# A graph attention layer: order of the row groups, place of w_lo, order of the first loads and of den

## The edit

It does four things. The second output group takes its rows from row group 5 of x, not 3, so that its dot products are formed at pairs 10 to 12 of the normalising loop and not at 6 to 8 (the host orders adj's tiles in the same way). `w_lo` is formed by GpSimd behind the low half of pair 13 and not by VectorE behind pair 9. `wst`, the columns of W for the score vectors, is the first load of SyncE's queue, and the first block pair of x the first of ScalarE's. On TensorE den comes before both halves of the last products with W, not between them.

```diff
-    TURN = 2
+    ORDER = [2, 5, 0, 1, 3, 4, 6, 7]
...
     def rows_of(g):
-        return (g + TURN) % NG
+        return ORDER[g]
...
-            for q in range(XS // 2):
+            sp.dma_start(wst[:, :, :].rearrange("p c f -> p (c f)"), wsat).then_inc(wst_in, 16)
+            for q in range(1, XS // 2):
                 load_x(sp, q)
...
                 rest_16(q)
                 if q % 2 == 0 and q // 2 + 2 < len(BATCH):
                     to_rstd(q // 2 + 2)
+                if q == 13:
+                    pool.wait_ge(whi_done, 1)
+                    pool.tensor_tensor(w_lo[:, :, :], wraw[:, :, :], w_hi[:, :, :].bitcast(F32), ALU.subtract).then_inc(wlo_done, 1)
...
         def _(act):
+            load_x(act, 0)
             act.dma_start(acol[:, :], a_cols).then_inc(wst_in, 16)
-            act.dma_start(wst[:, :, :].rearrange("p c f -> p (c f)"), wsat).then_inc(wst_in, 16)
...
-                    g, t = (q - XN) // 2 - TURN, (q - XN) % 2
-                    if 0 <= g < EARLY:
+                    g, t = ORDER.index((q - XN) // 2), (q - XN) % 2
+                    if g < EARLY:
                         act.wait_ge(own_done, own_dots(g) + 2 * GB + GB * t)
...
-                    t = q - 2 * (TURN + g)
+                    t = q - 2 * rows_of(g)
...
                 dots_r(q)
-                if q == 9:
-                    dve.wait_ge(whi_done, 1)
-                    dve.tensor_tensor(w_lo[:, :, :], wraw[:, :, :], w_hi[:, :, :].bitcast(F32), ALU.subtract).then_inc(wlo_done, 1)
...
                 pe.wait_ge(z_out, 2 * GB * NG)
-                pe.wait_ge(slo_done, 2 * k + 1)
-                for ib in range(GB):
-                    times_w(last_ps(ib), ib, slice(0, D), (0,))
                 pe.wait_ge(merge_done, NG)
                 for b in range(GB):
                     mm = pe.matmul(e_ps[:, 0, 2 * b:2 * b + 2], etot[:, b * P:(b + 1) * P], ones[:, :], start=True, stop=True)
                 mm.then_inc(den_mm, 1)
+                pe.wait_ge(slo_done, 2 * k + 1)
+                for ib in range(GB):
+                    times_w(last_ps(ib), ib, slice(0, D), (0,))
                 pe.wait_ge(slo_done, 2 * k + 2)
...
-    adjt = np.roll(adjt, -2, axis=0).reshape(-1, P, 2 * GW)
+    adjt = adjt[[2, 5, 0, 1, 3, 4, 6, 7]].reshape(-1, P, 2 * GW)
```

## What the kernel has to compute

```python
h = maximum(layernorm(x), 0)                      # normalised rows
attn_a = sigmoid(concat([adj @ h, h]) @ Wa.T + ba)
attn_b = sigmoid(concat([adj @ h, h]) @ Wb.T + bb)
hw = h @ W_sa
scores = (hw @ a_sa[:256])[:, None] + (hw @ a_sa[256:])[None, :]
e = where(adj != 0, exp(-leaky_relu(scores, 0.01)), 0)
x_a = (e / (e.sum(axis=1, keepdims=True) + 1e-5)) @ hw
x_b = adj @ (h @ W_gcnb) + b_gcnb
out = x + sigmoid(attn_a * x_a + attn_b * x_b)
```

## Where the time went without the edit

| | |
|---|---|
| time, median of 3 runs | 664.98 us (663.88 to 665.54) |
| profiled execution: time, span | 665.55 us, 663.7 us |
| TensorE matmul (PE) busy | 642.5 us, 97% |
| weight load (PEld) busy | 438.5 us, 66% |
| VectorE (DVE) busy | 518.6 us, 78% |
| ScalarE (ACT) busy | 396.1 us, 60% |
| GpSimd (POOL) busy | 385.8 us, 58% |
| HBM traffic | 153.84 MB, mean 232 GB/s |

### Profiler output for the unedited kernel

One profiled execution on the slowest core, in us unless ns is written; L12 is line 12 of the kernel. 1 busy time (PEld: TensorE's weight loads), 2 busy tenths in 40 slices (PEclk: granted clock), 3 DMA queues, 4 the chain that ended last, 5 costly groups with the idle time before them and its releaser, 6 DMA issues.

```text
span 663.7 us, 9034 instructions
## 1 busy us (share of the span) xinstructions
PE 642.5 (97%) x3016; PEld 438.5 (66%) x3016; DVE 518.6 (78%) x927; ACT 396.1 (60%) x599; POOL 385.8 (58%) x203
## 2 busy tenths in 40 slices
PE   6979989999999999999999999999999999999996
PEld 3323666767677666667667677677666676766785
DVE  6798989677986786857777599897976888666694
ACT  5567856566664665545656477564854656554663
POOL 4556556474675546635465456975576447544494
PEclk9999989999999999999999999999999999999999
DMA  9997836675577757866587655965587666876340
GB/s 328 405 403 270 333 123 207 228 232 194 170 293 260 225 183 239 323 199 210 197 257 270 215 163 188 355 230 174 186 307 268 198 212 216 261 243 193 123 158 33
DMA packets 45838, 153.84 MB, mean 232 GB/s; under 512 B 6240, under 2 KB 6880, under 8 KB 45792
## 3 DMA queue, kind: packets, MB, share of 16 engines
q1 hardware_dynamic: 23472, 82.20, 36.0%
q10 hardware_dynamic: 22320, 71.07, 31.9%
HBM read 149.03 MB, written 4.21 MB: 231 GB/s over the span
## 4 chain that ended last, share of the span: by engine, by line
PE 90%; DVE 5%; POOL 2%; DMA 2%; ACT 1%; issue 1%; ACTq 0%; DVEq 0%; POOLq 0%
PE attn_ps L824 17%; PE attn_ps L826 17%; PE attn_ps L825 17%; PE conv_ps L807 14%; PE conv_ps L808 14%; PE post_ps L850 2%; PE post_ps L852 2%; PE post_ps L851 2%; DVE junk L607 2%; DMA xin<-in_x 2%; DVE stats L590 1%; PE post_ps L894 1%; PE attn_ps L807 1%; DVE x_lo L613 1%; PE attn_ps L808 1%
## 5 line engine op out<-in xcount | busy, mean ns | idle before, releaser
L388 POOL TENSOR_TENSOR esum<-esum,g_all 128x1024 f32<-128x1024 f32 x120 | 296.1, 2468 | 230.6 <-DVE g_lo L650 228.7
L650 DVE TENSOR_TENSOR g_lo<-g_all,g_hi 128x1024 fp32r<-128x1024 f32 x128 | 204.5, 1598 | 72.0 <-ACT g_hi L471 71.6
L471 ACT ACTIVATE g_hi<-g_all 128x1024 fp32r<-128x1024 f32 x128 | 135.1, 1056 | 154.6 <-PE attn_ps L826 152.6
L824 PE MATMUL attn_ps<-g_hi,x_hi 128*128 128x512 f32 x508 | 204.5, 403 | 3.3 <-DVE g_lo L650 1.8
L826 PE MATMUL attn_ps<-g_lo,x_hi 128*128 128x512 f32 x508 | 198.9, 392 | 0.0
L825 PE MATMUL attn_ps<-g_hi,x_lo 128*128 128x512 f32 x508 | 198.6, 391 | 0.0
L640 DVE SCALAR_TENSOR_TENSOR g_all<-e_ps,cap,raw 128x512 f32<-128x512 f32 x256 | 179.0, 740 | 11.2 <-ACT e_ps L464 10.7
L464 ACT ACTIVATE e_ps<-lbc,nr 128x512 f32<-128x512 f32 x256 | 166.7, 680 | 28.0 <-DVE g_all L640 17.8
L807 PE MATMUL conv_ps<-raw,xh 128*128 128x512 bf16 x424 | 164.8, 389 | 0.0
L808 PE MATMUL conv_ps<-raw,xl 128*128 128x512 bf16 x424 | 164.1, 387 | 0.0
L824 PEld LDWEIGHTS attn_ps<-g_hi,x_hi 128*128 128x128 f32 x508 | 95.7, 188 | 24.5 <-DVE g_lo L650 2.3
(11 more groups left out here) (93 smaller groups left out, 505.0 us busy)
## 6 DMA issues: line engine op xcount, KB each, us to landing
raw<-in_adjt ACTq DMA_DIRECT2D x125, 512.0 KB, 4.1
raw<-in_adjt SPq DMA_DIRECT2D x120, 512.0 KB, 4.6
raw_more<-in_adjt SPq DMA_DIRECT2D x11, 512.0 KB, 11.7
xres<-in_x SPq DMA_DIRECT2D x8, 512.0 KB, 6.5
out<-xres SPq DMA_DIRECT2D x7, 512.0 KB, 3.1
xin<-in_x ACTq DMA_DIRECT2D x12, 256.0 KB, 6.4
xg<-in_x SPq DMA_DIRECT2D x6, 512.0 KB, 7.0
lbc<-l_scratch ACTq DMA_DIRECT2D x8, 256.0 KB, 5.3
```

What stands on the lines that cost most here:

```text
L388: pool.tensor_tensor(s, s, src, ALU.add).then_inc(esum_done, 1)
L471: act.activation(g_hi[:, p % RH, :, :], g_all[:, p % RG, :, :], ACT.Copy).then_inc(ghi_done, 1)
L650: dve.tensor_tensor(g_lo[:, p % RH, :, :], g_all[:, p % RG, :, :], g_hi[:, p % RH, :, :].bitcast(F32), ALU.subtract).then_inc(glo_done, 1)
L824: pe.matmul(attn_ps[:, f, :], x_hi[:, j, cols], hi, start=(j == 0), stop=False)
```

## Measured

Run time stayed within half a per cent, up by 0.46%.

The changed kernel took 668.49 us (median of 5 runs, 666.47 to 668.71) against 664.98 us: a ratio of 1.0046, with a 95% interval of 1.0029 to 1.0062. The profiled execution took 666.71 us, with a span of 664.9 us.

A forecast was written before the change was run, and what follows sets the result against it. TensorE was taken to bound the kernel (97% busy), starved in the first 75 us; 2.4 to 3 us from three waits, less 0.5 for w_lo, plus 0.2 for den, made about 2.5 us: 662.4 us, range 659.6 to 665.2.

The forecast's parts named there:

- the price of w_lo on GpSimd: On GpSimd, in front of the last two pairs of the normalising: w_lo there gives back 0.5 us.
- a dot of 1.38 us: In VectorE's queue between 36 and 52 us: some second-group dots take 1.38 us; the change takes them out.
- three waits of TensorE: TensorE's waits for low halves of normalised pairs, 0.71, 2.29 and 0.96 us: 2.4 to 3 us of 3.96 comes back.
- the dots' return at pairs 10 to 12: On VectorE in the normalising: the second group's twelve dots come back four pairs later; no separate time given.
- passed on because TensorE is busy behind: Behind the normalising: the sum of about 2.5 us earlier reaches the end, as TensorE is busy there.
- the losing side: Late dots and GpSimd's w_lo before pairs 13 to 15 starve TensorE 3 to 4 us beyond savings: 667.3 us; slower 0.08.
- 0.2 was forecast: At the last products with W on TensorE: den's move off the place between the two halves adds 0.2 us gain.

## Looking back

### Why the prediction of a faster kernel was wrong

The forecast was 662.4 us, 2.5 us faster; the kernel came out 3.5 us slower by the medians, 3.1 us by the ratio of 1.0046 and 2.6 us by the 1.0039 of a second set of runs.

**The main cause is w_lo on GpSimd, at a place where VectorE has two-tensor work.** w_lo took 2.83 us there, behind the low half of pair 13. VectorE's first dot product of pair 13 took 2.60 us instead of 0.41 and ended 0.3 us behind w_lo; the second fell on GpSimd's next operation and took 1.36 us. ScalarE does not start on pair 15 until these dots are done, and VectorE not with the next stage until pair 15 is: 13.57 us from pair 12's `x_lo` to the first product `g_all` of the next stage instead of 10.50. TensorE's wait for that stage's `g_lo` (the low half of e) then ended at 96.85 us instead of 93.72, 25.1 us behind VectorE's start in both. With w_lo alone put back on VectorE this stretch was 10.51 us and the kernel took 664.94 us, a ratio of 1.0006 (0.9993 to 1.0019) to the kernel before, where the full change has 1.0046 and, run again, 1.0039.

**The step that failed was the price of w_lo on GpSimd.** The prediction gave back 0.5 us for it, as work ahead of the last pairs on GpSimd. It measured 3.06 us (13.57 - 10.51), and it lay on another engine, VectorE, for which the prediction had put nothing. When GpSimd instead filled a buffer for 2.65 us at the same place, reading nothing, a dot took 0.41 us and an `x_lo` 0.69 us under it, and the stretch grew by 0.46 us, not 3.06: the delay of GpSimd's queue is the small part, and near the 0.5 us forecast. That kernel had a ratio of 1.0020, and its interval of 1.0007 to 1.0032 is too wide to tell 0.46 us from 1.3. The Trainium skill has this in "SBUF — State Buffer", section "SBUF: two separate sides": VectorE and GpSimd share a pair of ports that one instruction holds to its end, and a VectorE operation with two inputs in SBUF is held off only by a GpSimd operation that reads SBUF. The trace agrees on both counts, 2.60 us under w_lo and 0.41 us under the fill. The profile of the kernel before had shown it too, in a dot of 1.38 us that the prediction named without asking why: it started at 41.28 us and ended at 42.66, 0.29 us behind a subtraction on GpSimd (40.97 + 1.40 = 42.37):

```profile
40.97 1.40 POOL L364 TENSOR_TENSOR xl<-xn,xh 128x512 f16<-128x512 f32 x1 [3.08 <-ACT xh L441]
```

**The late dots, the twelve moved to pairs 10 to 12, made it worse.** With the second group's dots put back at pairs 6 to 8 and w_lo left on GpSimd, w_lo fell on pair 14, VectorE had 2.07 us of idle time in front, the stretch was 11.78 us and the ratio 1.0016. So 1.8 of the 3.1 us that the stretch grew come only with the late dots, which fill that hole and bring VectorE's work under w_lo.

**A second step failed: the waits moved, and what they gave was not passed on.** The prediction expected three waits of TensorE, 3.96 us together, to give 2.4 to 3 us. TensorE did reach pair 9 at 45.99 us instead of 48.58, 2.6 us earlier. But the sum had no price for the dots' return at pairs 10 to 12. With w_lo put back and the late dots kept, TensorE waited 0.22, 0.71 and 1.61 us for the low halves of pairs 9, 11 and 13, together 2.54 us, so that 1.42 us were saved. Nor were these "passed on because TensorE is busy behind". Behind the normalising stage TensorE takes its operands from VectorE, and VectorE has no slack there: in the kernel before, VectorE's read `zc` of the first block's product with W, which frees the place for the third block's, ended at 84.13 + 0.33 = 84.46 us, and the third block's product started at 84.60:

```profile
84.13 0.33 DVE L671 TENSOR_SCALAR zc<-post_ps,own 128x1 f32<-128x1 f32 x2
```

```profile
84.60 0.30 PE L850 MATMUL post_ps<-w_hi,s_hi 128*128 128x258 f32 x1
```

With w_lo put back and the late dots kept, TensorE waited there 0.55 us for `s_lo`, the low half of a finished product on its way to W, and 0.92 us for `zc`, 1.47 us against the 1.42 saved, and the time was that of the kernel before.

**The prediction named the losing side, with the wrong engine.** It gave late dots and w_lo in front of pairs 13 to 15 as the way to a slower kernel, 667.3 us, with 0.08. Its own terms, 3 to 4 us lost beyond what is saved, make 668.0 to 669.0 us of 664.98, and the 668.49 measured lies there; but the loss was put on TensorE's waits for low halves. TensorE did wait there, 1.64 + 0.31 + 1.49 us, but all its waits for low halves from pair 8 on came to 3.64 us, less than the 3.96 before; what it lost for good it lost through VectorE's start on the stage behind, 3.12 us late.

**The two small parts.** With den in front of the last products with W, the time from the start of the last attn product to the end of the span was 664.9 - 655.68 = 9.22 us instead of 663.7 - 654.15 = 9.55, so 0.33 us, where 0.2 was forecast. The first loads: the first block of x was ready at 4.64 us instead of 3.44, 1.2 us later, and pair 12 in one execution at the same time all the same. With these two parts alone the ratio was 1.0005 (0.9993 to 1.0018). With the first loads alone put back it was 1.0025 (1.0014 to 1.0036), an interval that overlaps that of the full change run again, 1.0026 to 1.0052: whether they add something to the loss is not settled.

### What to carry to other kernels

Work moved from VectorE to GpSimd can still cost VectorE its time if both then read two tensors at once, as here. Look in the trace for what VectorE would do during the GpSimd operation, and for VectorE operations that take three to six times their usual duration (here 1.36 and 2.60 us instead of 0.41) and end just behind one of GpSimd's. Before pricing a wait that a change removes, follow the next stage's operands: here two chains met within 0.14 us, and what one of them gained became a wait for the other.

### What the runs showed of the hardware

- A GpSimd subtraction of 128x1028 in fp32 took 2.83 us under VectorE's work and 2.39 us in the run with the old row order; VectorE's dots of two SBUF tensors took 0.41 us free and up to 2.61 us beside it, and 0.41 us beside a GpSimd fill of 2.65 us.
- The same program reached pair 12 at 58.16 us in one execution and at 59.11 in another, while the 13.57 us behind agreed: the scatter between executions of this kernel arises in part before pair 12.
- TensorE's granted clock between 90 and 100 us was 0.83 in one execution of the kernel before, and 1.00 and 0.90 in two of the changed one, behind the same wait; that hid 3.13 - 0.33 - 1.2 = 1.6 us of the loss in the first pair of profiles (TensorE's delay at 96 us, less den's gain, less the difference of the spans). The other profiles with den in front agree: behind that wait they took 568.1 us where the clock was 1.00, and 569.6 to 569.7 us where it was 0.83 or 0.90.
